# Score matmuls on half of the array's rows, in two alternating halves

### What is the reference?

```python
def xattn(q, ctx, Wq, Wk, Wv, Wo, scale, mask):   # 16 heads of 8
    s = (heads(q @ Wq.T) @ heads(ctx @ Wk.T).T) / scale
    return (softmax(where(mask == 0, -inf, s)) @ heads(ctx @ Wv.T)) @ Wo.T
x = x + xattn(layernorm(x), ctx, ..., sqrt(128), no mask) + bo
z = layernorm(x)
x = x + layernorm(z + gated_attention(z)) * g + b
x = x + xattn(layernorm(x), ctx, ..., sqrt(8), mask)  # with biases of q, k, v, o
x = x + bit_linear(silu(conv3(bit_linear(x, w1))), w2)   # w1: 512x128, w2: 128x512
return x
```

### What does the change do?

Each head's score matmuls read only the partitions that hold the head: 50 rows for `st`, 48 for `sm`, from partition 0 or 64. The heads are reordered, so that every group of four has two heads in each half. In each half step the order is first head of `st`, then `sm` from the other half of the rows, then second head of `st`. The next half step has the two sides swapped. The zeros in `qst`, their memsets and DMAs go, and `qst` is half as large. The mask of layer 1 is added by four matmuls of 32 output partitions each, for both of the next two `st` tiles right behind `pv`; `pv` moves from the even halves to the odd ones, half a step later.

```diff
+PARTS = 6 * DH
+ROWS = PARTS + 2
+
+
+
+def max_tile(m):
+
+
+    return m // HG, 2 * (1 - m % 2) + m // 2 % 2
 
...
-        zeros16 = sb("zeros16", [128, 256], bf16)
...
-        qst = [[sb(f"qst{l}{i}", [128, H, S], bf16) for i in range(2)] for l in range(2)]
+        qst = [[sb(f"qst{l}{i}", [128, H // 2, S], bf16) for i in range(2)] for l in range(2)]
...
-        max_parts = [sb(f"max_parts{i}", [128, QT, 2, HG], bf16) for i in range(2)]
+        max_parts = [sb(f"max_parts{i}", [128, QT, 2, 2, 2], bf16) for i in range(2)]
...
-            sp.wait_ge(minus16_set, 2)
+            sp.wait_ge(minus16_set, 1)
 
             def place_minus_ones(layer, i):
 
                 for upper in range(2):
-                    sp.dma_start(kst[layer][i][64 * upper + 48:64 * upper + 64, :, :], minus16[:, :]).then_inc(k_ones[2 * layer + i], 16)
-
-            def place_zeros(layer, i, done):
-
-                for upper in range(2):
-                    sp.dma_start(qst[layer][i][64 * upper + 48:64 * upper + 64, 8 * upper:8 * upper + 8, :], zeros16[:, :]).then_inc(done, 16)
+                    sp.dma_start(kst[layer][i][64 * upper + PARTS:64 * upper + ROWS, :, :], minus16[0:16, :]).then_inc(k_ones[2 * layer + i], 16)
 
             place_minus_ones(0, 0)
             sp.dma_start(proj[:, 2:8, :], projT[:, 2:8, :]).then_inc(proj_in[1], 16)
             sp.dma_start(mask_i[:, :, :], mask.rearrange("(t p) k -> p t k", p=128)).then_inc(mask_in, 16)
             sp.dma_start(maskT_i[:, :, :], maskT.rearrange("(t p) q -> p t q", p=128)).then_inc(mask_in, 16)
-            place_zeros(0, 0, kq_read[0])
...
-                            sp.dma_start(kst[layer][b % 2][64 * upper:64 * upper + 48, :, :],
+                            sp.dma_start(kst[layer][b % 2][64 * upper:64 * upper + PARTS, :, :],
                                          k_scratch[k].rearrange("p (d h) c -> (p d) h c", d=DH)[:, 8 * upper:8 * upper + 8, :]).then_inc(kq_read[k], 16)
                     elif kind == "read_q":
                         layer, b = BLOCKS[k]
                         old = AT_BLOCK.get((layer, b - 2))
                         if old is not None:
                             sp.wait_ge(st_filled, 2 * PER_BLOCK * (old + 1))
-                            place_zeros(layer, b % 2, kq_read[k])
                         sp.wait_ge(q_written, 48 * (NTH[("write_q", k, 0)] + 1))
                         for upper in range(2):
                             heads = slice(8 * upper, 8 * upper + 8)
-                            sp.dma_start(qst[layer][b % 2][64 * upper:64 * upper + 48, heads, :],
+                            sp.dma_start(qst[layer][b % 2][64 * upper:64 * upper + PARTS, :, :],
                                          q_scratch[k].rearrange("p (d h) c -> (p d) h c", d=DH)[:, heads, :]).then_inc(kq_read[k], 16)
                     elif kind == "max_t":
                         layer, b = BLOCKS[k // NJ]
                         j = k % NJ
                         wait_emptied(sp, task)
-                        for part in range(2):
-                            row = 64 * (HG * j // 8) + 6 * DH + part
-                            sp.dma_start(qst[layer][b % 2][row:row + 1, HG * j:HG * j + HG, :],
-                                         max_rows[k % 2][HG * part:HG * part + HG, :]).then_inc(max_placed[k % 2], 16)
+                        for upper in range(2):
+                            sp.dma_start(qst[layer][b % 2][64 * upper + PARTS:64 * upper + ROWS, 2 * j:2 * j + 2, :],
+                                         max_rows[k % 2][HG * upper:HG * upper + HG, :]).then_inc(max_placed[k % 2], 16)
...
-            def clear_q(layer, i, upper):
-
-                other = qst[layer][i][64 * (1 - upper):64 * (1 - upper) + 64, 8 * upper:8 * upper + 8, :]
-                nc.gpsimd.memset(other.rearrange("p h c -> p (h c)").bitcast(f32), 0.0).then_inc(q_zeros, 1)
-                pool.wait_ge(q_zeros, 4 * layer + 2 * i + upper + 1)
-
...
-            clear_q(0, 0, 0)
-            clear_q(0, 0, 1)
...
-                        link(nc.gpsimd.tensor_copy(max_parts[k % 2][:, :, 0, :], row_max[k % 2][:, :, :]))
-                        nc.gpsimd.tensor_tensor(max_parts[k % 2][:, :, 1, :], row_max[k % 2][:, :, :],
-                                                max_parts[k % 2][:, :, 0, :], ALU.subtract).then_inc(max_split, 1)
+                        full = row_max[k % 2][:, :, :].rearrange("p t (u v) -> p t u v", u=2)
+                        link(nc.gpsimd.tensor_copy(max_parts[k % 2][:, :, :, 0, :], full))
+                        nc.gpsimd.tensor_tensor(max_parts[k % 2][:, :, :, 1, :], full,
+                                                max_parts[k % 2][:, :, :, 0, :], ALU.subtract).then_inc(max_split, 1)
...
-                    m_out = row_max[u % 2][:, n // HG, n % HG:n % HG + 1]
+                    t, g = max_tile(n)
+                    m_out = row_max[u % 2][:, t, g:g + 1]
                     if layer == 0:
                         nc.vector.tensor_reduce(m_out, sm[count % 2][:, :], X, ALU.max).then_inc(max_taken, 1)
                     else:
                         dve.wait_ge(max_taken, count - 1)
-                        nc.vector.tensor_tensor_reduce(masked[:, n % 2, :], sm[count % 2][:, :], mask_max[:, n // HG, :],
+                        nc.vector.tensor_tensor_reduce(masked[:, n % 2, :], sm[count % 2][:, :], mask_max[:, t, :],
                                                        1.0, MASK_EXP, ALU.add, ALU.max, m_out).then_inc(max_taken, 1)
...
-            def scores_t(n):
-
-                step, odd = n // 2, n % 2
-                k, j, kt = step // PER_BLOCK, step // KT % NJ, step % KT
-                layer, b = BLOCKS[k]
-                ks, qs, u = kst[layer][b % 2], qst[layer][b % 2], step // KT
-                if kt == 0 and not odd:
-                    pe.wait_ge(max_placed[u % 2], 32 * (u // 2 + 1))
-                if n >= NST:
-                    pe.wait_ge(exp_done, n - NST + 1)
-                if layer == 1:
-                    if n == 2 * PER_BLOCK * AT_BLOCK[(1, 0)]:
-                        pe.wait_ge(mask_set, 3)
-                    nc.tensor.matmul(st[n % NST][:, :, :], id16[:, :], mask_exp[:, kt, :, :], start=True, stop=False)
-                for g in range(2):
-                    h = HG * j + 2 * odd + g
-                    ins = nc.tensor.matmul(st[n % NST][:, g, :], ks[:, h % 8, 128 * kt:128 * kt + 128], qs[:, h, :],
-                                           start=layer == 0, stop=layer == 0 or g == 1)
-                ins.then_inc(st_filled, 1)
-
-            def scores(u, n):
-
-                k, j, t, g = u // NJ, u % NJ, n // HG, n % HG
-                layer, b = BLOCKS[k]
-                count = 8 * u + n
-                if j == 0 and n == 0:
-                    pe.wait_ge(kq_read[k], 96)
-                    if b < 2:
-                        pe.wait_ge(k_ones[2 * layer + b], 32)
-                        pe.wait_ge(q_zeros, 4 * layer + 2 * b + 2)
-                if count >= 2:
-                    pe.wait_ge(max_taken, count - 1)
-                h = HG * j + g
-                nc.tensor.matmul(sm[count % 2][:, :], qst[layer][b % 2][:, h, 128 * t:128 * t + 128],
-                                 kst[layer][b % 2][:, h % 8, :], start=True, stop=True).then_inc(sm_filled, 1)
+            def spread_mask(n):
+
+                step = n // 2
+                k, kt = step // PER_BLOCK, step % KT
+                if n == 2 * PER_BLOCK * AT_BLOCK[(1, 0)]:
+                    pe.wait_ge(mask_set, 3)
+                pe.wait_ge(exp_done, n - NST + 1)
+                for i in range(4):
+                    nc.tensor.matmul(st[n % NST][32 * i:32 * i + 32, :, :], id16[:, 32 * i:32 * i + 32],
+                                     mask_exp[:, kt, :, :], start=True, stop=False)
+
+            def scores(n, count):
+
+                if n is not None:
+                    step, half = n // 2, n % 2
+                    k, j, kt = step // PER_BLOCK, step // KT % NJ, step % KT
+                    layer, b = BLOCKS[k]
+                    u = step // KT
+                    if kt == 0 and not half:
+                        pe.wait_ge(max_placed[u % 2], 32 * (u // 2 + 1))
+                    if n >= NST:
+                        pe.wait_ge(exp_done, n - NST + 1)
+                    rows = slice(64 * half, 64 * half + ROWS)
+                    ks, qs = kst[layer][b % 2][rows, :, 128 * kt:128 * kt + 128], qst[layer][b % 2][rows, :, :]
+                    nc.tensor.matmul(st[n % NST][:, 0, :], ks[:, 2 * j, :], qs[:, 2 * j, :], start=layer == 0, stop=layer == 0)
+                if count is not None:
+                    um, m = count // 8, count % 8
+                    km, jm = um // NJ, um % NJ
+                    lm, bm = BLOCKS[km]
+                    if jm == 0 and m == 0:
+                        pe.wait_ge(kq_read[km], 64)
+                        if bm < 2:
```

(37 more changed lines are left out.)

### What does the profiler show before the change?

The page is one execution under the profiler, slowest core; times in us unless marked ns, Lnnn a source line. Parts: engine busy times, 40 slices in busy tenths (PEclk is TensorE's granted clock), DMA queues, the critical chain, the costliest instruction groups (busy, mean ns, idle before and its releaser), DMA issues.

```text
span 363.0 us, 6935 instructions
## 1 busy us (share of the span) xinstructions
PE 301.5 (83%) x2328; PEld 147.7 (41%) x2370; DVE 264.8 (73%) x688; ACT 211.2 (58%) x457; POOL 99.8 (28%) x215
## 2 busy tenths in 40 slices
PE   2418699997999999999998978999999888988442
PEld 1303344353445544544453434544454434434231
DVE  3869677876777996686789697787658887643673
ACT  2202267665676677465666758475555866686543
POOL 8936206102621673043405000063301000100100
PEclk9999899999999999999999999999999999999755
DMA  7999941271242084115041500020450000000000
GB/s 214 244 215 120 275 70 67 68 121 27 89 87 90 3 218 103 45 48 128 3 103 56 122 0 2 16 90 0 102 91 0 3 0 3 15 3 2 0 13 16
DMA packets 24402, 26.08 MB, mean 72 GB/s; under 512 B 2864, under 2 KB 21680, under 8 KB 23600
## 3 DMA queue, kind: packets, MB, share of 16 engines
q1 hardware_dynamic: 24096, 25.51, 30.7%
q10 hardware_dynamic: 272, 0.13, 0.1%
HBM read 13.44 MB, written 9.96 MB: 64 GB/s over the span
## 4 chain that ended last, share of the span: by engine, by line
PE 60%; DVE 12%; ACT 9%; issue 7%; DMA 7%; SPq 2%; POOL 2%; another core or an unknown queue 0%; DVEq 0%; ACTq 0%
PE st L799 14%; PE pv L831 14%; PE sm L816 10%; PE st L796 7%; DMA qst<-q_scratch 4%; ACT probs L504 4%; DVE masked L623 3%; PE side L848 2%; DVE row_max L620 2%; PE side L860 1%; DMA ctx_sb<-ctxT 1%; PE side L876 1%; PE side L881 1%; PE side L917 1%; PE side L856 1%
## 5 line engine op out<-in xcount | busy, mean ns | idle before, releaser
L504 ACT ACTIVATE probs<-st 128x512 f32<-128x512 f32 x256 | 138.8, 591 | 8.6 <-PE st L799 8.2
L623 DVE CUSTOM_DVE_ANT_0 masked<-sm,mask_max 128x512 bf16<-128x512 f32 x128 | 86.5, 688 | 32.0 <-PE sm L816 24.7
L620 DVE TENSOR_REDUCE row_max<-sm 128x1 f32<-128x512 f32 x128 | 84.6, 687 | 32.9 <-PE sm L816 27.9
L799 PE MATMUL st<-qst,kst 128*128 128x256 bf16 x512 | 99.5, 276 | 8.9 <-ACT probs L504 3.8
L816 PE MATMUL sm<-kst,qst 128*128 128x512 bf16 x231 | 90.4, 392 | 10.7 <-DMA qst<-q_scratch 6.2
L831 PE MATMUL pv<-probs,vst 128*32 128x256 f32 x1024 | 81.8, 391 | 1.0
L799 PEld LDWEIGHTS st<-qst,kst 128*128 128x128 bf16 x512 | 42.7, 98 | 60.7 <-ACT probs L504 18.4
L796 PE MATMUL st<-mask_exp,id 128*128 128x512 bf16 x111 | 42.7, 385 | 3.2 <-ACT probs L504 2.7
L471 POOL CAST max_parts<-row_max 128x8 bf16<-128x8 f32 x32 | 6.4, 201 | 123.2 <-DVE row_max L623 89.9
L816 PEld LDWEIGHTS sm<-kst,qst 128*128 128x128 bf16 x256 | 25.1, 99 | 23.1 <-DVE row_max L620 9.2
L831 PEld LDWEIGHTS pv<-probs,vst 128*32 128x32 f32 x1024 | 20.1, 108 | 32.7 <-issue 22.4
(11 more groups left out here) (119 smaller groups left out, 348.1 us busy)
## 6 DMA issues: line engine op xcount, KB each, us to landing
kst<-k_scratch SPq DMA_DIRECT2D x16, 384.0 KB, 5.6
k_scratch<-k_parts SPq DMA_DIRECT2D x8, 384.0 KB, 2.7
qst<-q_scratch SPq DMA_DIRECT2D x16, 192.0 KB, 5.3
k_scratch<-k_parts SPq DMA_DIRECT2D x8, 256.0 KB, 3.0
q_scratch<-q_parts SPq DMA_DIRECT2D x8, 192.0 KB, 2.2
kst<-minus SPq DMA_DIRECT2D x8, 128.0 KB, 9.0
qst<-zeros SPq DMA_DIRECT2D x16, 64.0 KB, 6.6
k_scratch<-k_parts SPq DMA_DIRECT2D x8, 128.0 KB, 2.8
```

The lines of the kernel that those rows point to most:

```text
L504: nc.scalar.activation(probs[step % NP][:, 2 * odd:2 * odd + 2, :], st[half % NST][:, :, :], ACT.Exp, scale=SCALES[layer]).then_inc(exp_do ...
L620: nc.vector.tensor_reduce(m_out, sm[count % 2][:, :], X, ALU.max).then_inc(max_taken, 1)
L623: nc.vector.tensor_tensor_reduce(masked[:, n % 2, :], sm[count % 2][:, :], mask_max[:, n // HG, :], 1.0, MASK_EXP, ALU.add, ALU.max, m_out ...
L799: ins = nc.tensor.matmul(st[n % NST][:, g, :], ks[:, h % 8, 128 * kt:128 * kt + 128], qs[:, h, :], start=layer == 0, stop=layer == 0 or g ...
```

### How long did it take before?

| | |
|---|---|
| time, median of 3 runs | 365.95 us (364.52 to 366.81) |
| profiled execution, span | 363.0 us |
| PE matmul busy | 301.5 us (83%) |
| DVE busy | 264.8 us (73%) |
| ACT busy | 211.2 us (58%) |
| POOL busy | 99.8 us (28%) |
| PE's share of the chain that ended last | 60% |
| mean granted TensorE clock | 0.964 |

### What happened to the run time?

Run time went up by 5.2%.

| | before | after |
|---|---|---|
| time, median | 366.02 us (364.52 to 366.81, 4 runs) | 385.9 us (383.37 to 389.45, 4 runs) |
| profiled span | 363.0 us | 381.6 us |
| PE busy | 301.5 us (83%) | 295.8 us (78%) |
| DVE busy | 264.8 us (73%) | 260.9 us (68%) |
| mean granted clock | 0.964 | 0.947 |

The ratio after to before is 1.052, with a 95% interval of 1.046 to 1.059. The kernel became slower by 5%, although no engine has more to do. Ratios leave out the runs that a lower granted clock made over 1.5% longer than the fastest, so they differ a little from the quotient of the medians. The kernel before was timed again beside the experiments: 364.1 us beside the first four, 365.6 us beside the last three.

A forecast was written before the change was run, and what follows sets the result against it. The prediction took PE to bound the kernel where the change acts. From 365.95 us it subtracted 27 us of returned PE saving and 1 us at the start, giving 338 us, with a range of 322 to 356 us.

The forecast's parts named there:

- the price of the mask's wait for ACT: Layer 1 mask: it now waits for ACT one tile earlier; named among reasons for a partial return, with no size given.
- PE bounds the kernel: Where the change acts: PE is busy for 86.7 of 90 us, DVE for 68.7, ACT for 59.4, from 90 to 180 us.
- The halves overlap: Score matmuls: sm runs in one half of the rows while the two st run in the other; full overlap gives 0.21 us.
- The saving of 0.16 us of PE time per half step, 41 us in all: Score matmuls: a half step falls from 0.43 to about 0.27 us, over 256 half steps.
- The mask's cost: Layer 1 mask: unchanged at about one 512-column stream per tile, if its four column groups run together.
- Two thirds of it come back, 27 us: Whole kernel: of 41 us saved on PE, 27 return, given DVE's untouched work, two sm buffers and the mask's earlier wait.
- The start and the tail: Start: missing memsets and transfers of zeros are worth 1 us. Tail after 320 us: stays.
- The rival: Score steps: halves don't overlap, each division change costs about 0.1 us, adding 13 us, to 379; slower by over 1%: 0.07.

### Why was the prediction wrong?

The forecast was 338 us, faster by 8%; measured were 385.9 us, slower by 5%.

**The main cause.** The mask of layer 1 was moved to stand two tiles ahead, right behind the product with the values. The second mask of each pair can start only when ACT has read two of the three `st` buffers (score tiles that wait for their exponential), one exponential sooner than the old place asked, and PE, which works in order, holds back the score matmuls behind it. With the masks alone put back at the start of their own half step, the changed kernel took 360.5 us instead of 385.9 (ratios to the kernel before of 0.990 and 1.052); with the early place alone (and the product with the values half a step later) put into the kernel before, that took 395.3 us instead of 364.1. In the profile PE's wait for ACT at the mask is 22.2 us against 6.5 with the late place, and layer 1, the layer with the mask, takes 174.4 us against 150.8. Waits alone are enough: in the kernel before with the early mask, three of the four blocks of layer 1 lost 21.6 us together at a granted clock of 1.00.

**The step that failed.** It is the price of the mask's wait for ACT. The prediction saw the wait ("The mask now also waits for ACT one tile earlier") and gave it no price of its own. It put it, with the two `sm` buffers between PE and DVE, among the reasons for holding back 14 of the 41 us that it expected PE to save; the early place alone cost 23 to 25 us. It had read the order of the engines from their busy time (ACT 59.4 of 90 us), and a share of busy time says nothing of a wait in order: ACT also copies `pv`, the projections and the row maxima between exponentials, and one such copy while PE wants the next buffer stops PE. One such wait, 1.02 us until 224.75 us, has ACT busy with a copy of 0.38 us and one of 0.59 us ahead of the exponential that frees the buffer. From this step alone came the wrong sign.

**PE bounds the kernel.** Right for the kernel before, but by a narrow margin. It had PE busy for 96% of 90 to 180 us, and when ACT and DVE were given half their work on the scores it fell by only 9 us, to 356.1 us. With the halves of the rows (and the mask late) the same relief took 19 us, from 360.5 to 341.4: there PE is no longer the limit as much as the ring of waits among PE, ACT and DVE.

**The halves overlap.** Right: two matmuls of different halves start within 0.01 us of each other, and each is as long as with 128 rows (0.39 us for 512 columns, 0.28 for 256). That the time does not go by the rows was taken for granted from rows that held matmuls of 128 rows only; the profile after shows it. The Trainium skill, "TensorE: Matmul & The Clock Gate", Part 3, says that matmuls in distinct groups of rows run at the same time, and this trace agrees.

**The saving of 0.16 us of PE time per half step, 41 us in all.** Over-sized. In layer 0 a half step of scores alone fell from 0.44 to 0.32 us with the change of division included, and in layer 1, where the mask stands at each half step, the two kernels need the same, 0.66 and 0.65 us. For 128 half steps in each layer that is about 15 and 1 us, an estimate from these distances; with ACT and DVE relieved, 12.0 and 3.2 us were measured. The mask's cost, forecast as unchanged, rose by one change of division, 0.33 us to the next matmul against 0.23. The prediction named changes of division at 0.1 us each, which is what was measured, but counted one per step in its rival and only 0.06 us per half step in its sum. Before, scores, mask and projections were all matmuls on the whole array, and only the product with the values (and narrow transposes) differed; now scores differ from all else. The Trainium skill, "TensorEngine Tiling (Array Packing)", Key Properties, says that changing the tiling mode drains TensorE; the added 0.10 us agrees with that.

**Two thirds of it come back, 27 us.** Wrong. With the mask put back, 3.6 us did, 1%. With ACT and DVE relieved 14.7 us did. So some 11 us are hidden by ACT and DVE. That was the reason that the prediction gave for taking only two thirds, and the 14 us it held back are near it; but it took them from a saving of 41 us where the kernel had about 16. Part of the 11 us may come from the product with the values standing half a step later: with it put back, the mask late, layer 1 took 147.0 us instead of 150.8, but the whole kernel 363.8 us, with a stretch of 23.9 us at half the clock in layer 0. That point stays open.

**The start and the tail.** The missing zeros were to bring 1 us at the start. The first exponential starts at 44.4 us before and at 45.0 after, so nothing came. The tail is as forecast: from the last exponential to the end 31.2 us before and 31.3 after.

**The rival.** Slower because halves do not overlap and each step pays one change of division, 379 us, is on the measured side by chance: the halves do overlap, and its price of 0.1 us per change was right. The four column groups of the mask are innocent as well: with the mask in one matmul at the early place the kernel took 387.4 us, at the late place 361.6 us.

### What carries over to other kernels?

Work moved ahead in an in-order queue takes its waits with it; price the wait by when the buffer's reader is done in the timeline, not by that reader's busy share, and count what stands behind it. A packed matmul saves only what the changes of the array's division around it leave: here 0.21 us saved by overlap met two changes of 0.1 us. When one engine is relieved, see how far the next ones are: here DVE was already busy for 76% of 90 to 180 us.

### What did the runs show of the hardware beyond what was expected?

The granted clock fell to the lower level, 1.2 GHz, in the middle of the changed kernel, where the kernel before held 2.4 GHz from 90 to 320 us. These are the stretches that have the falls, in the profile after, with the one ahead of each of the last two:

```profile
215.30:218.70 3.40, 3.40 (x30) 1.74 (x28) 1.30 (x3) 2.45 (x6) 0.00 (x0) 0.57 0.00 1
218.80:225.50 6.70, 4.05 (x48) 1.31 (x45) 4.45 (x14) 3.96 (x7) 0.39 (x2) 0.97 0.01 2
225.50:228.90 3.40, 3.40 (x25) 2.15 (x27) 2.13 (x7) 2.07 (x4) 0.00 (x0) 0.56 0.02 5
...
304.00:314.20 10.20, 9.59 (x72) 3.99 (x72) 5.67 (x16) 4.47 (x10) 0.00 (x0) 0.52 0.01 3
...
290.00:304.00 14.00, 9.51 (x115) 3.29 (x114) 10.70 (x30) 9.21 (x20) 0.83 (x2) 0.98 0.01 2
```

Ahead of two of the falls PE was busy for only 4.05 of 6.7 us and 9.51 of 14 us. In the low stretches PE is busy nearly throughout, since its matmuls take longer (0.61 us for an `sm` at 225.09 us, 0.39 elsewhere). If PE sets the pace in them, the 17 us at 0.52 to 0.57 of full speed cost about 8 us (3.4 x 0.43 + 3.4 x 0.44 + 10.2 x 0.48). The first of them lies in layer 0, so about 6.4 us fall on layer 1. This is an estimate; with the 15.7 us by which the wait at the mask is longer than with the mask late, it would account for 22 of the 23.6 us between the two in layer 1. With the mask late all four blocks of layer 1 are at 1.00. But the falls do not need the early mask. With the mask late and in one matmul, the profile has 17.1 us at 0.50 from 191.3 us on, and with the product with the values put back 23.9 us at 0.50 from 193.5 us on, after stretches in which PE was busy for 14.96 of 17.3 and 15.72 of 18.3 us. What set them off was not tried.
